# Embedding gather written out as 96 transfers that index the id table itself; ids handed over one n-gram length at a time

## The diff under test

- The ids are no longer copied to a ring: each gather takes its column of `ids`, now [128, n-gram, tile], and all 16 batches stand written out, without a loop.
- The three hashes are transposed and copied one after another, each handed over by its own count; the gathers of a batch go n-gram by n-gram, and the semaphores of the gather buffers are split by n-gram.
- The hash is folded into a symmetric range, so that two operations over all three hashes at the end fall away; one cast is new (`tok_low`).
- Only the halo columns of the token tile are cleared; the main token load no longer waits for it, and one of the two halo loads is issued by ACT.
- Two memsets (`gramsT`, `row`) go from DVE to POOL, ahead of the first gather.
- For the last batch ACT copies its part of the transposed rows earlier in its order.

```diff
-            sp.wait_ge(sem("tok_clear"), 1)
             sp.dma_start(tok_i[:, HALO:HALO + P], xr).then_inc(sem("tok_in"), 16)
+            sp.wait_ge(sem("tok_clear"), 2)
             sp.dma_start(tok_i[1:NT, 0:HALO], xr[0:NT - 1, P - HALO:P]).then_inc(sem("tok_in"), 16)
-            sp.dma_start(tok_i[0:NT - 1, HALO + P:], xr[1:NT, 0:2]).then_inc(sem("tok_in"), 16)
...
         def _(act):
+            act.wait_ge(sem("tok_clear"), 2)
+            act.dma_start(tok_i[0:NT - 1, HALO + P:], xr[1:NT, 0:2]).then_inc(sem("tok_in"), 16)
...
-            pool.memset(tok_i[:, :], 0).then_inc(sem("tok_clear"), 1)
+            pool.memset(tok_i[:, 0:HALO], 0).then_inc(sem("tok_clear"), 1)
+            pool.memset(tok_i[:, HALO + P:], 0).then_inc(sem("tok_clear"), 1)
...
-            pool.wait_ge(sem("ids_made"), 1)
-            def gather(b, u):
-                hold(pool, sem(f"grams_in{u}"), 16 * TPB * NG * ((b - u) // 2) if isinstance(b, int)
-                      else 8 * TPB * NG * (b - u))
-                pool.tensor_copy(id_ring[:, u, :].rearrange("p (t n) -> p t n", n=NG),
-                                 ids[:, bass.ds(b * TPB, TPB), :]).then_inc(sem("ids_staged"), 1)
-                hold(pool, sem("ids_staged"), b + 1)
-                hold(pool, sem("grams_used"), b - 1)
-                for t in range(TPB):
-                    for n in range(NG):
-                        k = t * NG + n
-                        pool.indirect_dma_start(grams[:, u, t, n, :], None, emb[n],
-                                                bass.IndirectOffsetOnAxis(ap=id_ring[:, u, k:k + 1], axis=0))\
-                            .then_inc(sem(f"grams_in{u}"), 16)
-            steps(pool, 0, 2, 7, 2, B - 1, gather)
+            pool.memset(gramsT[:, :, :, :], 0.0).then_inc(sem("gramsT_clear"), 1)
+            pool.memset(row[:, :, :, :], 0.0).then_inc(sem("row_clear"), 1)
+            for b in range(B):
+                if b > 1:
+                    hold(pool, sem("grams_used"), b - 1)
+                for n in range(NG):
+                    if b == 0:
+                        hold(pool, sem("ids_made"), n + 1)
+                    for t in range(TPB):
+                        pool.indirect_dma_start(grams[:, b % 2, t, n, :], None, emb[n],
+                                                bass.IndirectOffsetOnAxis(ap=ids[:, n, b * TPB + t:b * TPB + t + 1], axis=0))\
+                            .then_inc(sem(f"grams_in{b % 2}_{n}"), 16)
...
-            pe.wait_ge(sem("hashed"), 1)
             for n in range(NG):
-                last = pe.transpose(bank[0][:, n * NT:(n + 1) * NT], hsh[:, n, 1:], ident[0:NT, 0:NT])
-            last.then_inc(sem("ids_turned"), 1)
+                pe.wait_ge(sem("hashed"), n + 1)
+                pe.transpose(bank[5 + n][:, 0:NT], hsh[:, n, 1:], ident[0:NT, 0:NT]).then_inc(sem("ids_turned"), 1)
...
-                    pe.wait_ge(sem(f"grams_in{v}"), 8 * TPB * NG * (b - v) + 16 * TPB * NG)
                     after(pe, sem("gramsT_a"), b - 1)
                     after(pe, sem("gramsT_b"), b - 1)
                     for n in range(NG):
+                        pe.wait_ge(sem(f"grams_in{v}_{n}"), 8 * TPB * (b - v) + 16 * TPB)
...
-            dve.memset(gramsT[:, :, :, :], 0.0)
-            dve.memset(row[:, :, :, :], 0.0)
...
-            chain(dve.tensor_copy(tok_f[:, :], tok_i[:, :]))
+            dve.tensor_copy(tok_f[:, :], tok_i[:, :])
+            chain(dve.tensor_scalar(tok_low[:, :], tok_i[:, :], -LOWER, None, ALU.add))
+            def ids_out(n):
+                dve.wait_ge(sem("ids_turned"), n + 1)
+                dve.tensor_copy(ids[:, n, :], bank[5 + n][:, 0:NT]).then_inc(sem("ids_made"), 1)
...
                 chain(dve.scalar_tensor_tensor(out=t, in0=h, scalar=float(VOCAB), in1=token, op0=ALU.mult, op1=ALU.add))
                 chain(dve.tensor_scalar(q, t, 1.0 / HASHED, BIG, ALU.mult, ALU.add))
+                if n:
+                    ids_out(n - 1)
                 chain(dve.tensor_scalar(q, q, -BIG, -float(HASHED), ALU.add, ALU.mult))
-                chain(dve.tensor_tensor(dst, t, q, ALU.add))
-            chain(dve.tensor_scalar(h_q[:, :, 1:], hsh[:, :, 1:], 0.0, float(HASHED), ALU.is_lt, ALU.mult))
-            chain(dve.tensor_tensor(hsh[:, :, 1:], hsh[:, :, 1:], h_q[:, :, 1:], ALU.add))
-            dve.sem_inc(sem("hashed"), 1)
-            dve.wait_ge(sem("ids_turned"), 1)
-            dve.tensor_copy(ids[:, :, :].rearrange("p t n -> p n t"),
-                            bank[0][:, 0:NG * NT].rearrange("p (n t) -> p n t", n=NG)).then_inc(sem("ids_made"), 1)
+                dve.scalar_tensor_tensor(out=dst, in0=t, scalar=LOWER, in1=q, op0=ALU.add, op1=ALU.add)\
+                    .then_inc(sem("hashed"), 1)
+                dve.wait_ge(sem("hashed"), n + 1)
```

More of the change, by code:

```diff
@@ L49 @@
 BIG = 1.5 * 2.0 ** 23
+LOWER = (HASHED - 1) / 2.0
 FG = 4
@@ L162, in build @@
         tok_f = sb("tok_f", [NT, HALO + P + 2], F32)
+        tok_low = sb("tok_low", [NT, HALO + P + 2], F32)
         hsh = sb("hsh", [NT, NG, P + 1], F32)
         h_t = sb("h_t", [NT, P + 1], F32)
-        h_q = sb("h_q", [NT, NG, P + 1], F32)
-        ids = sb("ids", [P, NT, NG], U32)
-        id_ring = sb("id_ring", [P, 2, TPB * NG], U32)
+        h_q = sb("h_q", [NT, 1, P + 1], F32)
+        ids = sb("ids", [P, NG, NT], U32)
         grams_mem = sb("grams_mem", [P, 2 * TPB * NG * C], F32)
@@ L279, in build @@
         block = ctx.enter_context(nc.Block())
+        xr = x.rearrange("b (t p) -> (b t) p", p=P)
         @block.sync
         def _(sp):
-            xr = x.rearrange("b (t p) -> (b t) p", p=P)
-            sp.wait_ge(sem("tok_clear"), 1)
             sp.dma_start(tok_i[:, HALO:HALO + P], xr).then_inc(sem("tok_in"), 16)
+            sp.wait_ge(sem("tok_clear"), 2)
             sp.dma_start(tok_i[1:NT, 0:HALO], xr[0:NT - 1, P - HALO:P]).then_inc(sem("tok_in"), 16)
-            sp.dma_start(tok_i[0:NT - 1, HALO + P:], xr[1:NT, 0:2]).then_inc(sem("tok_in"), 16)
             sp.dma_start(wemb[:, :], proj_w).then_inc(sem("wemb_in"), 16)
@@ L724, in embed @@
                     act.activation(sd[:, v, :], mv[:, v, :, 1], ACT.Sqrt, bias=eps[:, :]).then_inc(sem("sd_made"), 1)
+                    if last_gather(s):
+                        turn(s, u)
                     act.wait_ge(sem("nmr_made"), b + 1)
@@ L736, in embed @@
                         .then_inc(sem("xsT_made"), 1)
-                if last_gather(s):
-                    turn(s, u)
             steps(act, 0, 4, 5, 2, B + 1, embed)
@@ L873, in _, with push @@
             dve.wait_ge(sem("tok_in"), 48)
-            chain(dve.tensor_copy(tok_f[:, :], tok_i[:, :]))
[L876 to L881, removed]
+            dve.tensor_copy(tok_f[:, :], tok_i[:, :])
[3 more added lines that the diff above has]
+                dve.tensor_copy(ids[:, n, :], bank[5 + n][:, 0:NT]).then_inc(sem("ids_made"), 1)
+            def push(dst, h, j, n):
+                m = dst.shape[-1]
+                t, q = h_t[:, 0:m], h_q[:, 0, 0:m]
+                token = tok_low[:, HALO + P + j - m:HALO + P + j]
                 chain(dve.scalar_tensor_tensor(out=t, in0=h, scalar=float(VOCAB), in1=token, op0=ALU.mult, op1=ALU.add))
                 chain(dve.tensor_scalar(q, t, 1.0 / HASHED, BIG, ALU.mult, ALU.add))
+                if n:
+                    ids_out(n - 1)
                 chain(dve.tensor_scalar(q, q, -BIG, -float(HASHED), ALU.add, ALU.mult))
-                chain(dve.tensor_tensor(dst, t, q, ALU.add))
-            push(hsh[:, 0, :], tok_f[:, HALO - 2:HALO - 2 + P + 1], 0)
-            push(hsh[:, 1, :], hsh[:, 0, :], 1)
-            push(hsh[:, 2, 1:], hsh[:, 1, 0:P], 1)
-            chain(dve.tensor_scalar(h_q[:, :, 1:], hsh[:, :, 1:], 0.0, float(HASHED), ALU.is_lt, ALU.mult))
-            chain(dve.tensor_tensor(hsh[:, :, 1:], hsh[:, :, 1:], h_q[:, :, 1:], ALU.add))
-            dve.sem_inc(sem("hashed"), 1)
-            dve.wait_ge(sem("ids_turned"), 1)
-            dve.tensor_copy(ids[:, :, :].rearrange("p t n -> p n t"),
-                            bank[0][:, 0:NG * NT].rearrange("p (n t) -> p n t", n=NG)).then_inc(sem("ids_made"), 1)
+                dve.scalar_tensor_tensor(out=dst, in0=t, scalar=LOWER, in1=q, op0=ALU.add, op1=ALU.add)\
+                    .then_inc(sem("hashed"), 1)
+                dve.wait_ge(sem("hashed"), n + 1)
+            push(hsh[:, 0, :], tok_f[:, HALO - 2:HALO - 2 + P + 1], 0, 0)
+            push(hsh[:, 1, :], hsh[:, 0, :], 1, 1)
+            push(hsh[:, 2, 1:], hsh[:, 1, 0:P], 1, 2)
+            ids_out(2)
             dve.wait_ge(sem("ident_made"), 1)
@@ L936, in _ @@
                             bank[4][:, P:P + 2 * FC * NE].rearrange("p (c e) -> p c e", e=NE)).then_inc(sem("biases_made"), 1)
+            dve.wait_ge(sem("gramsT_clear"), 1)
+            dve.wait_ge(sem("row_clear"), 1)
             dve.sem_inc(sem("setup_done"), 1)
```

## The computation

```python
for j in range(n):                                   # n = 2, 3, 4
    h = (h * 64 + byte_sequence[:, j:j + L]) % 25000
emb = table[h]                                       # [16, L, 128]
out = zeros(16, 256, 128); out[:, n//2 : n//2 + L] = emb
combined = concatenate([out_2, out_3, out_4], -1)    # [16, 256, 384]
h = einsum('bsk,dk->bsd', combined, proj_w) + proj_b
h = h + spiking_attention(layernorm(h))   # normalizes by mean and variance over all 4096 tokens
h = h + mixture_of_experts(layernorm(h))  # 32 experts, top 2
```

## The kernel as it stood

| what | before |
|---|---|
| time, median of 3 runs | 490.29 us (489.12 to 491.99) |
| span of the profiled execution | 489.5 us |
| busy PE / DVE / ACT / POOL | 355.7 / 301.5 / 238.6 / 287.2 us |
| gathers of the embedding (POOL, line 376) | 96, 92.4 us busy, mean 963 ns |
| idle time ahead of these gathers | 38.2 us |
| idle time of PE ahead of its transposes of gathered rows (line 486) | 61.9 us, ended by the gathers' DMA |

### One profiled run, no edit

How to read it: one execution, slowest core, us unless ns; L and a number is a source line. 1 busy time by engine, 2 the same in 40 slices (tenths; PEclk the granted TensorE clock), 3 DMA queues, 4 the chain that set the end, 5 groups by cost and what they waited for, 6 DMA issues and landing times. The chain is left out here.

```text
span 489.5 us, 12195 instructions
## 1 busy us (share of the span) xinstructions
PE 355.7 (73%) x2936; PEld 293.4 (60%) x2937; DVE 301.5 (62%) x1312; ACT 238.6 (49%) x581; POOL 287.2 (59%) x354
## 2 busy tenths in 40 slices
PE   1126455554557989999998835999999999999300
PEld 1125454454554546666665512999999999999200
DVE  7622323232333588999998561777777777777297
ACT  0121121212122289888897323677777777777100
POOL 1777767776750012687888774366666566666461
PEclk9996755566688799999999556899999999999755
DMA  2153535354549000011111111233222222210194
GB/s 54 47 173 113 170 114 176 113 166 120 155 133 242 2 1 2 23 47 41 35 39 45 52 50 50 71 95 93 82 79 81 77 81 83 65 41 12 40 359 117
DMA packets 52968, 43.27 MB, mean 88 GB/s; under 512 B 7606, under 2 KB 49346, under 8 KB 52942
## 3 DMA queue, kind: packets, MB, share of 16 engines
q1 hardware_dynamic: 40558, 26.03, 19.1%
q0 software_dynamic: 8160, 14.84, 9.4%
q10 hardware_dynamic: 4224, 2.10, 1.5%
HBM read 30.15 MB, written 14.81 MB: 92 GB/s over the span
## 5 line engine op out<-in xcount | busy, mean ns | idle before, releaser
L421 POOL DMA_INDIRECT results<-row_mem,pair_i x95 | 93.3, 982 | 67.3 <-issue 51.8
L376 POOL DMA_INDIRECT grams_mem<-in_L_tok_emb,id_ring x96 | 92.4, 963 | 38.2 <-issue 24.4
L676 PE MATMUL bank<-row_mem,att_mem 128*128 128x128 f32 x760 | 101.9, 278 | 0.0
L676 PEld LDWEIGHTS bank<-row_mem,att_mem 128*128 128x128 f32 x760 | 93.9, 194 | 0.1
L1195 DVE SCALAR_TENSOR_TENSOR gramsT_mem<-bank,att_mem,gramsT_mem 128x128 f32<-128x128 f32 x190 | 57.9, 346 | 41.9 <-ACT gramsT_mem L827 38.5
L827 ACT ACTIVATE gramsT_mem<-bank,att_mem 128x128 f32<-128x128 f32 x190 | 59.3, 363 | 49.3 <-PE bank L676 49.3
L412 POOL DMA_INDIRECT regions<-row_mem,slot x64 | 63.0, 985 | 18.9 <-issue 15.2
L486 PE MATMUL bank<-ident,grams_mem 128*128 128x128 f32 x96 | 23.8, 419 | 61.9 <-DMA grams_mem<-in_L_tok_emb,id_ring 61.9
L690 PE MATMUL bank<-wd,gramsT_mem 128*128 x380 | 63.3, 289 | 0.0
L835 ACT ACTIVATE att_mem<-wgu_mem 128x516 f32 x95 | 60.0, 631 | 0.5 <-issue 0.4
L486 PEld LDWEIGHTS bank<-ident,grams_mem 128*128 128x128 f32 x96 | 17.8, 216 | 65.5 <-DMA grams_mem<-in_L_tok_emb,id_ring 42.0
(11 more groups left out here) (241 smaller groups left out, 633.3 us busy)
## 6 DMA issues: line engine op xcount, KB each, us to landing
grams_mem<-regions SPq DMA_DIRECT2D x95, 66.0 KB, 1.8
wgu_mem<-in_L_ffn_Wg SPq DMA_DIRECT2D x16, 256.0 KB
wgu_mem<-in_L_ffn_Wu SPq DMA_DIRECT2D x16, 256.0 KB
wd<-in_L_ffn_Wd SPq DMA_DIRECT2D x16, 256.0 KB
wgu_mem<-results SPq DMA_DIRECT2D x8, 512.0 KB, 7.5
regions<-pad_row SPq DMA_DIRECT2D x1, 2112.0 KB, 11.6
out_h<-h_all ACTq DMA_DIRECT2D x8, 256.0 KB, 2.6
grams_mem<-in_L_tok_emb,id_ring POOLq DMA_INDIRECT x96, 2.6
```

The costliest lines, as they stand in the source:

```text
L376: pool.indirect_dma_start(grams[:, u, t, n, :], None, emb[n], bass.IndirectOffsetOnAxis(ap=id_ring[:, u, k:k + 1], axis=0))\
L421: pool.indirect_dma_start(results, bass.IndirectOffsetOnAxis(ap=pair_i[:, u, :], axis=0), yy[:, u % YR, :], None, bounds_check=NPAIR - 1, ...
L676: last = pe.matmul(bank[u % 2][:, c * P:(c + 1) * P], wr[:, u % WR, c * P:(c + 1) * P], xgT[:, u % 2, :], start=True, stop=True)
```

## Expected

The prediction took POOL issuing gathers to bound the kernel up to 146 us. Its terms, 10 (between batches) + 4.1 (start) + 0.5 (ACT's order) = 14.6 us, took 490.3 to 475.7 us, range 472 to 480.

## Measured

New time over old: 0.9653, so faster.

| what | after |
|---|---|
| time, median of 6 runs | 474.52 us (472.00 to 474.87) |
| time before, median of 6 runs | 490.77 us (489.12 to 491.99) |
| ratio to before | 0.9653, 95% interval 0.9630 to 0.9676 |
| span of the profiled execution | 470.2 us (its own time 472.00 us) |
| gathers of the embedding (POOL, line 367) | 96, 91.6 us busy, mean 954 ns |

A forecast was written before the change was run, and what follows sets the result against it.

The forecast's parts named there:

- What bounds the kernel, and that a gain there reaches the end: Up to 146 us POOL issuing gathers is the bound; savings per batch and at the start come off nearly whole.
- The gap between batches: Between batches on POOL: removing the id copy and its wait saves about 0.67 us per step, 10 us over 15.
- The wait that is left at each batch's border: POOL's one remaining wait, on the gather buffer's release, was estimated to cost 0.1 us.
- the step before the change: Start-to-start time of two batches on POOL in the kernel before, taken as 8.32 us (129.00 to 137.32).
- That the buffer is released in time: Last batch's transposes start 1.6 us after its last gather, far inside the next batch's 7.5 us.
- The start: Ahead of the first gather: earlier loads, fewer DVE memsets and one hash instead of three bring it 4.6 us sooner.
- the cast of the tokens near 3.5 us: On DVE at the start: two memsets fewer and earlier loads move the cast from 5.01 to near 3.5 us.
- a first gather near 7.3 us: On POOL: needing one hash instead of three, the first gather starts near 7.3 us instead of 11.91.
- The 0.5 us taken off for gathers slowed by VectorE's setup: Deducted from the start's 4.6 us, as DVE's setup work was taken to have slowed the first gather (1.19 us).
- ScalarE's new order for the last batch: At the last batch, ACT's new order was to give 0.5 us.
- The way to end slower: POOL's written-out code arrives late, adding over 0.2 us to each of 96 gathers, some 19 us: 495 us; slower 0.02.
- That later stages only shift: Stages behind the embedding should only shift in time; no gain or loss was counted for them.

The follow-up runs named there:

- new start alone: Changed kernel's batch 0 and last-batch ACT order; batches 1 to 15 with ring, copy, waits, loop and old gather order as before the change: 486.31 us, ratio 0.9905.
- new gather alone: Kernel before, keeping its start (three hashes, one handover, memsets on VectorE), but batches written out and gathers indexing the id table: 478.48 us, ratio 0.9753.

## Looking back

### Why the prediction was right, and where its terms were off

The main cause of the measured outcome: until the last batch is embedded the kernel goes at the pace of GpSimd issuing gathers, and before the change GpSimd waited, ahead of each of 16 batches, for a copy of six id columns into a small ring that it had issued itself just before. The changed kernel starts its last gather at 127.37 us instead of 143.63, 16.26 us earlier, and takes 474.52 us instead of 490.77, 16.25 us less. Putting the copy and its wait back alone gave back 9.86 us of it at the last gather (483.38 us), and 0.83 us where the copy was issued a few gathers earlier and its wait kept (474.46 us). So it is the waiting that cost, not the copying. Batch 0's copy and wait, gone as well, are another 0.95 us (with the old start kept and the new gather, the first gather came at 10.96 us instead of 11.91), so this cause makes 10.8 us of the 16.26. The shorter start makes 3.28 us (with the old start kept and all else changed, the last gather came at 130.65 us and the kernel took 478.48 us), the loop, with one wait more per batch and the old order of the six gathers, 1.36 us (with the ring put back, the last gather came at 138.59 us with the loop and at 137.23 without; the three weren't taken apart). The 0.8 us left (16.26 - 10.81 - 3.28 - 1.36) are gathers inside a batch that follow each other a little closer than before (every 1.25 us instead of 1.26), for a reason that wasn't looked for.

Point by point:

- **What bounds the kernel, and that a gain there reaches the end.** Right. The median time minus the start of the last gather (of the profiled execution) is nearly a constant, 346.2 to 347.8 us, over seven kernels whose last gathers lie up to 18 us apart:

| kernel | last gather starts, us | time, us | difference |
|---|---|---|---|
| before | 143.63 | 490.77 | 347.1 |
| new start alone | 138.59 | 486.31 | 347.7 |
| ring put back, written out | 137.23 | 483.38 | 346.2 |
| new gather alone | 130.65 | 478.48 | 347.8 |
| ring's copy one step ahead | 128.20 | 474.46 | 346.3 |
| after | 127.37 | 474.52 | 347.2 |
| after, but its two memsets back on VectorE, behind the hashes (without one execution of 790.22 us) | 125.64 | 472.71 | 347.1 |

- **The gap between batches, forecast to give 10 us.** The mechanism was right, the size was too small: 12.1 us came between the first and the last gather. Two terms were off. The wait that is left at each batch's border was estimated at 0.1 us, 1.5 us over 15 steps. It costs nothing: the border has the same 0.30 us of idle time as every other gather. With the ring put back but its copy issued ahead of the batch before's last two gathers, two waits stood at the border, both fulfilled, and it was 0.30 us still. The other term is the step before the change: it was read off one batch that took 8.32 us, where the 15 steps took 8.36 us in the mean (8.67 the first, then 8.29 to 8.32 inside a pass of the loop and 8.36 to 8.38 into the next pass). That is 0.6 us over 15 steps. So a step fell from 8.36 to 7.56 us, by 0.80 and not by 0.67. That the buffer is released in time was right: no gather behind a batch's border had more than 0.31 us of idle time ahead of it. The Trainium skill, GPSIMD Engine Reference, section 2.1 Instruction dispatch, says that an instruction's completion gates whatever waits on its semaphore but doesn't hold back the next instruction of GpSimd; the traces of the two kernels with the ring put back agree, with 0.77 us from the copy's end to the gather behind it where that gather waits for the copy, and 0.15 us where it doesn't.

- **The start, forecast to give 4.6 us less 0.5.** It gave 4.16 us, so the sum was near, but by luck: one term too large and one cost that didn't come made up for each other. The step that failed is the cast of the tokens near 3.5 us, because two memsets no longer stood ahead of it on VectorE; from it followed a first gather near 7.3 us, which came at 7.75. The tokens were there at 2.88 us, yet the casts ended only at 4.81 and 4.88 us, just behind the end of the same two memsets, now on GpSimd (2.45 to 4.74 us). The hash chain began at 4.92 us against 5.26 before: 0.34 us of gain, where about 2 were possible. Its first instruction, before and after:

```profile
5.26 0.28 DVE L882 SCALAR_TENSOR_TENSOR h_t<-tok_f 32x129 f32<-32x129 f32 x1
```

```profile
4.92 0.28 DVE L876 SCALAR_TENSOR_TENSOR h_t<-tok_f,tok_low 32x129 f32<-32x129 f32 x1
```

  With the memsets moved behind the hashes the casts took 0.22 us, the chain began at 3.25 us and the first gather at 6.08. What did give the 4.16 us is the stretch from the chain's start to the first gather, 6.65 us before (5.26 to 11.91) and 2.83 after (4.92 to 7.75): one hash instead of three, and no copy ahead of batch 0. The 0.5 us taken off for gathers slowed by VectorE's setup didn't come: the first took 1.18 us, as before (1.19), and 1.18 or 1.19 us in all seven kernels, whether it started at 6.08 or at 11.91 us.

- **Why a memset on GpSimd stopped a cast on VectorE.** The run with the memsets moved shows that it does: the same cast on the same tokens takes 1.93 us with the memsets beside it and 0.22 without. In the four kernels that have them on GpSimd the cast started at 2.65, 2.76 and (twice) 2.88 us and each time ended at 4.81 us. The Trainium skill, SBUF — State Buffer, section Who interferes with whom, states a rule for it: VectorE in its two-port modes and GpSimd share one pair of ports, and whoever issues first has it for the whole instruction while the other fully blocks. This trace agrees in that the cast, which started 0.43 us after the first memset, did not get through beside it. It doesn't agree on the second memset: going by the starts in the trace it came at 3.77 us, 0.89 after the cast, and by the rule the cast would have had its turn ahead of it, but the cast ended only behind it. That it is this pair of ports was not isolated here; no other form of the cast was tried.

- **ScalarE's new order for the last batch, forecast to give 0.5 us.** From the start of the last gather to the first use of the statistics (the scaling of the covariance) it is 10.45 us before and 10.52 with the new gather but the old order; it is 10.03 after, and 9.52 to 10.11 in the four other kernels with the new order. So the gain is 0.4 us between before and after, near the forecast, but the kernels with the new order differ among themselves by as much, and no run changed this order alone. In the medians it doesn't show: they differ by 16.25 us, no more than the last gathers do.

- **The way to end slower, written-out code that arrives late.** It didn't happen. Gathers of the written-out batches start 1.25 to 1.26 us apart to the end, but for three in the first two batches (1.49, 1.30 and 1.33 us).

- **That later stages only shift.** Right for the median, not for the single profiled execution, whose span shrank by 19.3 us (489.5 to 470.2). Of the 3 us beyond 16.3, 2.95 lie in the short stretch from the covariance to the variances, 7.45 us before and 4.50 after. Busy time by engine in exactly that stretch, then TensorE's granted clock, the DMA share and GB/s; before:

```profile
154.08:161.53 7.45, 7.10 (x25) 4.66 (x26) 1.41 (x4) 0.38 (x1) 0.00 (x0) 0.57 0.80 172
```

 After, and then in the run with the copy one step ahead:

```profile
137.40:141.90 4.50, 4.15 (x25) 2.70 (x26) 1.42 (x4) 0.38 (x1) 0.00 (x0) 1.00 1.24 275
```

```profile
138.31:146.00 7.69, 7.34 (x25) 4.54 (x26) 1.42 (x5) 0.38 (x1) 0.00 (x0) 0.56 0.96 190
```

 The work is the same (25 matmuls), the granted clock is 1.00 in one and 0.57 and 0.56 in the others, that is, 2.4 GHz all the way or mostly 1.2 GHz. In the changed kernel with only its two memsets moved, nothing of this stretch changed, it took 7.45 us at 0.57; in the other three kernels it took 6.12 to 6.86 us at 0.72 to 0.63. The profiled execution after, at 472.00 us, was the fastest of its six; four of them took 474.50 to 474.87. So this looks like the luck of one execution rather than a part of the change; why the clock falls in some and not in others stays open. The attention behind it took 1.69 us less in the profiled execution after (126.99 against 125.30), the experts 1.99 more (177.35 against 179.34), and these two about cancel.

### What to carry to other kernels

Where one engine's queue sets the pace, look at the idle time ahead of the first instruction behind each border of its loop: a producer placed right ahead of its consumer on the same engine costs its completion every time (0.77 us here for a copy of 0.2 us), and it is nearly enough to issue it a few instructions earlier and to keep its wait; removing it altogether brought the last gather forward by another 0.83 us, which the medians (474.52 and 474.46 us) don't show. Taking work off one engine's critical start by giving it to its neighbour pays only if the neighbour's work doesn't block the first: follow the instruction that should now be free, and see whether it has grown. And before crediting a span's difference to a change, compare the profiled execution's own time with the median.

### What the runs showed of the hardware that wasn't expected

- A wait on GpSimd that is already fulfilled, with its no-op, adds nothing measurable between two gathers: 0.30 us of idle time with it and without.
- A cast of 32x132 on VectorE stretched from 0.22 to 1.93 us beside GpSimd's memsets of 1.37 and 0.97 us. It was not let in between the two memsets, although it had been there for nearly a microsecond when the first ended (2.88 to 3.82 us); the trace has the second memset starting at 3.77 us, without a gap.
- Inside a batch, gathers with the ring put back started every 1.25 us, in a loop or written out, those from the id table every 1.256 (7.54 us for six), and those of the kernel before every 1.26, with the same gather instructions as the ones put back in the loop. Over 96 gathers that is up to a microsecond. The cause wasn't looked for.
